# Opening of a window attention: narrow qk weights, keys in four chunks, idle matmuls between, and late weights loaded behind stages

### Which function is being tuned?

```python
def window_attention(x, wq, wk, wv, wo, go, bo):      # windows of 7x7 = 49 tokens, MID = 16
    Qw, Kw, Vw = to_win(conv(x, wq)), to_win(conv(x, wk)), to_win(conv(x, wv))
    attn = softmax(einsum('bci,bcj->bij', Qw, Kw) * MID ** -0.5, axis=-1)
    out = from_win(einsum('bij,bcj->bci', attn, Vw))
    return bn(conv(out, wo), go, bo, 1e-5)
x = window_attention(x, ...) + x
t = softmax(conv(x, wt, pad=1), axis=1)               # gate
x = silu(bn(conv(t, wp))) + x
# two depthwise and pointwise pairs with silu; three residual steps of two 3x3 convolutions;
# a 3x3 convolution with instance norm, masked 3x3 neighbour attention; a layer with a table function
```

### What does the change do?

- The qk weights are 64 columns wide instead of 128. Their product, in PSUM partitions 0 to 63, is copied to the four blocks of G by VectorE (two) and ScalarE (two) instead of VectorE alone (four).
- The keys come in four chunks of 4 windows (196 columns) in PSUM banks 0 to 3 instead of two chunks of 8. Three of them stand ahead of the first score group, the fourth behind it. Its four blocks are copied by ScalarE, while the other chunks are still shared with VectorE.
- The wv weights come in one transfer with the first half of the windows. Their copies into `kvz` are made by ScalarE (quadrants 0 and 1) and GpSimd (2 and 3), where ScalarE made all four.
- Idle matmuls: 10 instead of 7 at the start, 3 instead of 7 behind the qk product, and 1 new one ahead of the first scores.
- The weights of later stages are issued in three steps, behind the second subtraction of the softmax, behind the gate's transposition and behind the first pointwise convolution. The waits for three fixed tables are merged into one.

```diff
@@ -46,7 +46,8 @@
 TALL = 64 + TOK
-KVC = 8 * TOK
+KVC = GROUPS * TOK
+KV_BANKS = [0, 1, 2, 3]
@@ -222,8 +223,7 @@
                 at += w
-        qk_w = sb("qk_weights", [MID, 128 + 32])
-        wv_sb = sb("wv_quadrants", [128, MID])
+        qk_w = sb("qk_weights", [MID, 64 + 32])
         ident = sb("ident_sb", [128, 128])
@@ -252,7 +252,8 @@
-        xwin = sb("x_windows", [128, NWIN * TOK + 64 - TOK])
+        wv_x = sb("wv_and_x_windows", [128, MID + NWIN * TOK + 64 - TOK])
+        wv_sb, xwin = wv_x[:, 0:MID], wv_x[:, MID:]
         xp = sb("x_parity", [128, NPIX])
@@ -344,6 +345,12 @@
+        def key_block(k, b):
+            q = slice(32 * b, 32 * b + 32)
+            return (kvz[q, b, GROUPS * k:GROUPS * (k + 1), 0:TOK],
+                    psum[q, KV_BANKS[k], 0:KVC].rearrange("p (w t) -> p w t", t=TOK))
         def hidden(h, kind, first, n, chunk):
@@ -400,9 +407,9 @@
-        names = """in_qk in_wv in_xw0 in_xw1 in_ident in_vec in_xp in_tab in_ones in_fix
+        names = """in_qk in_xw0 in_xw1 in_ident in_vec in_xp in_fixed
             zero_first zero_g zero_kv zero_kv_pool zero_sx zero_maps
-            g_mm g_sb kv_mm kv_act kv_dve kv_v scaled xb kb_wide
+            g_mm g_sb kv_mm kv_act kv_dve kv_v kv_v_pool scaled xb kb_wide
             s_mm s_max s_sub s_exp s_v s_sum s_rec p_ready t_mm t_ev pv_mm pv_ev
@@ -424,17 +431,27 @@
             half = NWIN // 2 * TOK
-            sp.dma_start(xwin[:, 0:half], d["xw"][:, 0:half]).then_inc(S["in_xw0"], 16)
-            sp.dma_start(xwin[:, half:2 * half], d["xw"][:, half:]).then_inc(S["in_xw1"], 16)
+            sp.dma_start(wv_x[:, 0:MID + half], d["xw"][:, 0:MID + half]).then_inc(S["in_xw0"], 16)
+            sp.dma_start(xwin[:, half:2 * half], d["xw"][:, MID + half:]).then_inc(S["in_xw1"], 16)
             sp.dma_start(V[:, :], d["vec"]).then_inc(S["in_vec"], 16)
             sp.dma_start(x_pairs, d["xq"]).then_inc(S["in_xp"], 16)
-            for pk in PACKS:
-                sp.dma_start(pack_sb[pk][:, :], d["pack_" + pk]).then_inc(S["in_" + pk], 16)
-            sp.dma_start(ones_sb[:, :], d["ones"]).then_inc(S["in_ones"], 16)
-            sp.dma_start(ident16[:, :], d["fix"]).then_inc(S["in_fix"], 16)
-            sp.dma_start(tab_sb[:, :], d["tab"]).then_inc(S["in_tab"], 16)
+            def load(*names):
+                for pk in names:
+                    sp.dma_start(pack_sb[pk][:, :], d["pack_" + pk]).then_inc(S["in_" + pk], 16)
+            load("gate", "dw1", "prep")
+            sp.wait_ge(S["s_sub"], 2)
+            load("dw2", "w1", "w2")
+            sp.wait_ge(S["gt_ev"], 1)
+            load("c1", "mask", "c2")
+            sp.wait_ge(S["pw1_mm"], 1)
+            load("l3")
+            sp.dma_start(ones_sb[:, :], d["ones"]).then_inc(S["in_fixed"], 16)
+            sp.dma_start(ident16[:, :], d["fix"]).then_inc(S["in_fixed"], 16)
+            sp.dma_start(tab_sb[:, :], d["tab"]).then_inc(S["in_fixed"], 16)
@@ -457,6 +474,15 @@
             nc.gpsimd.memset(vb_sb[:, :, :, :, :], 0.0).then_inc(S["zero_sx"], 1)
+            pool.wait_ge(S["zero_kv"], 2)
+            pool.wait_ge(S["zero_kv_pool"], 2)
+            pool.wait_ge(S["zero_sx"], 3)
+            pool.wait_ge(S["in_xw0"], 16)
+            for b in (2, 3):
+                q = slice(32 * b, 32 * b + 32)
+                nc.gpsimd.tensor_copy(kvz[q, b, :, TOK:KVW], wv_sb[q, :].unsqueeze(1).to_broadcast([32, NWIN, MID])
+                                      ).then_inc(S["kv_v_pool"], 1)
+            pool.wait_ge(S["kv_v_pool"], 2)
@@ -552,23 +578,26 @@
             pe.wait_ge(S["zero_first"], 1)
-            idle(7, 3)
+            idle(10, 3)
             pe.wait_ge(S["in_qk"], 16)
-            nc.tensor.matmul(psum[:, 7, 0:32], qk_w[:, 0:128], qk_w[:, 128:160], start=True, stop=True
+            nc.tensor.matmul(psum[0:64, 7, 0:32], qk_w[:, 0:64], qk_w[:, 64:96], start=True, stop=True
                              ).then_inc(S["g_mm"], 1)
-            idle(7, 3)
+            idle(3, 3)
             pe.wait_ge(S["g_sb"], QUARTERS)
-            for k in range(2):
-                pe.wait_ge(S[f"in_xw{k}"], 16)
-                conv1(xwin[:, k * KVC:(k + 1) * KVC], G[:, :], k).then_inc(S["kv_mm"], 1)
+            def keys(k):
+                pe.wait_ge(S[f"in_xw{k // 2}"], 16)
+                conv1(xwin[:, k * KVC:(k + 1) * KVC], G[:, :], KV_BANKS[k]).then_inc(S["kv_mm"], 1)
-                pe.wait_ge(S["kv_act"], 2 * (i // 2 + 1))
-                pe.wait_ge(S["kv_dve"], 2 * (i // 2 + 1))
+                pe.wait_ge(S["kv_act"], 2 * (i + 1) if i < GROUPS - 1 else 2 * GROUPS + 2)
+                pe.wait_ge(S["kv_dve"], 2 * min(i + 1, GROUPS - 1))
                 if i == 0:
-                    pe.wait_ge(S["kv_v"], QUARTERS)
+                    pe.wait_ge(S["kv_v"], 2)
+                    pe.wait_ge(S["kv_v_pool"], 2)
                 if i == GROUPS - 1:
@@ -611,7 +640,12 @@
-            for i in range(GROUPS):
+            for k in range(GROUPS - 1):
+                keys(k)
+            idle(1, 7)
+            scores(0)
+            keys(GROUPS - 1)
+            for i in range(1, GROUPS):
                 scores(i)
...
@@ -1131,18 +1163,16 @@
             dve.wait_ge(S["g_mm"], 1)
-            for b in range(QUARTERS):
+            for b in (1, 3):
                 q = slice(32 * b, 32 * b + 32)
-                nc.vector.tensor_copy(G[q, q], psum[q, 7, 0:32]).then_inc(S["g_sb"], 1)
+                nc.vector.tensor_copy(G[q, q], psum[0:32, 7, 0:32]).then_inc(S["g_sb"], 1)
             dve.wait_ge(S["zero_kv"], 2)
             dve.wait_ge(S["zero_kv_pool"], 2)
-            for k in range(2):
+            for k in range(GROUPS - 1):
                 dve.wait_ge(S["kv_mm"], k + 1)
                 for b in (1, 3):
-                    q = slice(32 * b, 32 * b + 32)
-                    nc.vector.tensor_copy(kvz[q, b, 8 * k:8 * k + 8, 0:TOK],
-                                          psum[q, k, 0:KVC].rearrange("p (w t) -> p w t", t=TOK)
-                                          ).then_inc(S["kv_dve"], 1)
+                    dst, src = key_block(k, b)
+                    nc.vector.tensor_copy(dst, src).then_inc(S["kv_dve"], 1)
@@ -1505,7 +1535,6 @@
             act.dma_start(qk_w[:, :], d["qk"]).then_inc(S["in_qk"], 16)
-            act.dma_start(wv_sb[:, :], d["wv4"]).then_inc(S["in_wv"], 16)
@@ -1515,21 +1544,23 @@
-            act.wait_ge(S["in_wv"], 16)
-            for b in (0, 1, 2, 3):
+            act.wait_ge(S["zero_g"], 1)
+            act.wait_ge(S["g_mm"], 1)
+            for b in (0, 2):
                 q = slice(32 * b, 32 * b + 32)
-                if b < 2:
-                    act.wait_ge(S["zero_kv"], b + 1)
-                else:
-                    act.wait_ge(S["zero_kv_pool"], b - 1)
+                nc.scalar.copy(G[q, q], psum[32:64, 7, 0:32]).then_inc(S["g_sb"], 1)
+            act.wait_ge(S["in_xw0"], 16)
+            act.wait_ge(S["zero_kv"], 2)
+            for b in (0, 1):
+                q = slice(32 * b, 32 * b + 32)
                 nc.scalar.copy(kvz[q, b, :, TOK:KVW], wv_sb[q, :].unsqueeze(1).to_broadcast([32, NWIN, MID])
                                ).then_inc(S["kv_v"], 1)
-            for k in range(2):
+            act.wait_ge(S["zero_kv_pool"], 2)
+            for k in range(GROUPS):
                 act.wait_ge(S["kv_mm"], k + 1)
-                for b in (0, 2):
-                    q = slice(32 * b, 32 * b + 32)
-                    nc.scalar.copy(kvz[q, b, 8 * k:8 * k + 8, 0:TOK],
-                                   psum[q, k, 0:KVC].rearrange("p (w t) -> p w t", t=TOK)).then_inc(S["kv_act"], 1)
+                for b in (0, 2) if k < GROUPS - 1 else (0, 1, 2, 3):
+                    dst, src = key_block(k, b)
+                    nc.scalar.copy(dst, src).then_inc(S["kv_act"], 1)
...
```

More of the change, by code:

```diff
@@ L889, in _ @@
             idle(4, 6)
-            pe.wait_ge(S["in_ones"], 16)
+            pe.wait_ge(S["in_fixed"], 3 * 16)
             pe.wait_ge(S["nt_ev"], 1)
@@ L1020, in _ @@
             pe.wait_ge(S["in_l3"], 16)
-            pe.wait_ge(S["in_tab"], 16)
-            pe.wait_ge(S["in_fix"], 16)
             for u, (r0, nr) in enumerate(D_CHUNKS):
@@ L1864, in core_weights @@
     out = {"pack_" + pk: np.concatenate([parts[n] for n in names], 1) for pk, names in PACKS.items()}
-    out["qk"] = np.concatenate([np.tile(c11(L0["wk"]), (1, 4)), c11(L0["wq"])], 1)
-    out["wv4"] = np.tile(c11(L0["wv"]).T, (4, 1))
+    out["qk"] = np.concatenate([np.tile(c11(L0["wk"]), (1, 2)), c11(L0["wq"])], 1)
+    out["wv"] = np.tile(c11(L0["wv"]).T, (4, 1))
     brk = np.array(BREAKS, np.float16)
@@ L1920 @@
         img = x[image][:, ::-1] if flipped else x[image]
-        arrays = {"xw": windows(img), "xp": parity(img), "xq": row_pairs(img), **sides[flipped], **fixed}
+        weights = dict(sides[flipped])
+        arrays = {"xw": np.concatenate([weights.pop("wv"), windows(img)], 1), "xp": parity(img), "xq": row_pairs(img),
```

(1 more changed line is left out.)

### What does the profiler show before the change?

The page is one execution under the profiler, slowest core; times in us unless marked ns, Lnnn a source line. Parts: engine busy times, 40 slices in busy tenths (PEclk is TensorE's granted clock), DMA queues, the critical chain, the costliest instruction groups (busy, mean ns, idle before and its releaser), DMA issues.

```text
span 140.4 us, 3701 instructions; the slowest of 8 cores (138.7 to 140.4 us)
## 1 busy us (share of the span) xinstructions
PE 125.5 (89%) x1570; PEld 72.3 (52%) x1570; DVE 87.6 (62%) x212; ACT 70.3 (50%) x142; POOL 31.8 (23%) x48
## 2 busy tenths in 40 slices
PE   4996798999797979999999989999898999899970
PEld 2643566666343434444444867474367665355530
DVE  6289943074930057685884463786895974979960
ACT  4457870055364669875883044442212943886400
POOL 8709800000000000000000896200393006320000
PEclk9999999999999999999999999999999999999997
DMA  4999960000000000000000000000000000404001
GB/s 117 182 263 278 351 221 18 0 5 2 2 0 5 0 0 0 0 0 0 5 0 0 5 0 5 0 0 5 0 0 0 7 5 0 105 14 114 5 0 57
DMA packets 3983, 6.21 MB, mean 44 GB/s; under 512 B 880, under 2 KB 2752, under 8 KB 3968
## 3 DMA queue, kind: packets, MB, share of 16 engines
q1 hardware_dynamic: 3600, 5.57, 13.9%
q0 software_dynamic: 192, 0.40, 1.1%
q10 hardware_dynamic: 176, 0.02, 0.2%
HBM read 4.99 MB, written 0.20 MB: 37 GB/s over the span
## 4 chain that ended last, share of the span: by engine, by line
PE 76%; DVE 13%; ACT 3%; issue 3%; DMA 2%; DVEq 0%; ACTq 0%
PE psum L722 24%; PE psum L967 8%; PE psum L540 4%; PE psum L552 3%; PE psum L852 3%; PE psum L923 3%; PE psum L801 2%; PE psum L660 2%; DMA qk_weights<-qk 2%; PE psum L546 2%; PE psum L1061 2%; PE psum L1012 2%; PE psum L834 2%; PE psum L952 2%; PE psum L975 2%
## 5 line engine op out<-in xcount | busy, mean ns | idle before, releaser
L722 PE MATMUL psum<-keys_and_wv_then_pairs,w_w 128*64 128x392 f32 (+4 forms) x144 | 25.5, 506 | 1.3 <-DVE keys_and_wv_then_pairs L1261 1.1
L485 POOL TENSOR_SCALAR map_c<-keys_and_wv_then_pairs,vectors 32x392 f32<-32x392 f32 (+1 forms) x8 | 6.7, 836 | 60.9 <-DVE keys_and_wv_then_pairs L1298 60.3
L722 PEld LDWEIGHTS psum<-keys_and_wv_then_pairs,w_w 128*64 128x64 f32 x144 | 11.6, 135 | 14.5 <-issue 11.4
L552 PE MATMUL psum<-idle_zeros 128*128 128x256 bf16 x80 | 13.6, 299 | 1.0 <-DVE table_warmer L1126 1.0
L967 PE MATMUL psum<-reached,act_tables 128*32 128x392 f16 (+2 forms) x288 | 12.7, 306 | 0.5 <-DVE reached L1433 0.4
L722 PE MATMUL psum<-keys_and_wv_then_pairs,w_dw 128*64 128x336 f32 (+2 forms) x48 | 8.6, 506 | 2.2 <-DVE keys_and_wv_then_pairs L1232 1.1
L1284 DVE TENSOR_SCALAR keys_and_wv_then_pairs<-psum,vectors 64x392 f32<-64x392 f32 (+5 forms) x15 | 8.2, 548 | 2.3 <-PE psum L722 2.2
L552 PEld LDWEIGHTS psum<-idle_zeros 128*128 128x128 bf16 x80 | 7.4, 107 | 4.3 <-issue 2.1
L967 PEld LDWEIGHTS psum<-reached,act_tables 128*32 128x32 f16 x288 | 6.5, 96 | 5.8 <-DVE reached L1433 2.3
L1622 ACT ACTIVATE keys_and_wv_then_pairs<-psum,vectors 64x392 f32<-64x392 f32 (+5 forms) x15 | 7.8, 517 | 2.9 <-PE psum L722 2.7
L1636 ACT ACTIVATE keys_and_wv_then_pairs<-psum 64x392 f32<-64x392 f32 (+5 forms) x15 | 6.5, 434 | 4.5 <-PE psum L722 4.2
(11 more groups left out here) (212 smaller groups left out, 243.4 us busy)
## 6 DMA issues: line engine op xcount, KB each, us to landing
w_l<-pack_l SPq DMA_DIRECT2D x1, 768.0 KB, 12.1
w_dw<-pack_dw SPq DMA_DIRECT2D x2, 256.0 KB, 10.4
w_gate<-pack_gate SPq DMA_DIRECT2D x1, 464.0 KB, 8.9
x_windows<-xw SPq DMA_DIRECT2D x2, 196.0 KB, 3.2
x_parity<-xp SPq DMA_DIRECT2D x1, 392.0 KB, 5.2
near_products<-xq SPq DMA_DIRECT2D x1, 392.0 KB, 7.7
weighted<-argument SPq DMA_DIRECT2D x4, 98.0 KB, 2.9
weighted<-argument POOLq DMA_DIRECT2D x4, 98.0 KB, 3.0
```

Of the source, the lines that this page charges most:

```text
L485: nc.gpsimd.tensor_scalar(inner(PC, r0, nr)[at:at + 32], src[:, first:first + nr, 1 + q:1 + q + SIDE - 1:2], V[lanes, VCOL["vb"]:VCOL["vb" ...
L552: nc.tensor.matmul(psum[:, bk, 0:IDLE], zeros[:, 0:128], zeros[:, :], start=True, stop=True)
L722: mm = nc.tensor.matmul(psum[MAIN[h], bk, 0:n * SIDE], w[:, x, h, :], maps[h][:, span(h, first, n, entries), x:x + SIDE], start=(x == 0 an ...
```

### What were the times without the change?

| what | before |
|---|---|
| median of 3 runs | 141.96 us (141.78 to 142.6) |
| profiled execution, its time | 142.37 us |
| its span on the slowest core, core 6 (all cores) | 140.4 us (138.7 to 140.4) |
| mean granted TensorE clock, all cores | 0.993 to 1.000 |
| busy share of the span: PE, DVE, ACT, POOL | 89%, 62%, 50%, 23% |
| weight loads PEld | 52% |
| share of the chain that ended last: PE, DVE, ACT | 76%, 13%, 3% |
| DMA packets, bytes | 3983, 6.21 MB |

### Faster or slower?

New time over old: 0.9955, so close to no change.

The changed kernel took 141.45 us in the median of 9 runs (the kernel before, run beside it: 142.12 us). The ratio is 0.9955 with a 95% interval of 0.9936 to 0.9975: faster, but by 0.67 us, a third of the 1.9 us forecast, and outside the forecast range. Single runs in which the cores of one die were slowed, as one of 155.78 us here, are left out of all ratios and means.

The account below looks back on a forecast made before the run. The serial opening bounds the kernel through its first exponential. Gains there of 2.5 us at TensorE's full rate (two chances in three) or 0.8 us at half rate, with some later loss, made 1.9 us: 140.1 us, range 139.1 to 141.4.

Parts of the forecast that it names:

- 1.9 us forecast: Whole kernel: gain expected from weighing both TensorE rates, the full one at two chances in three, with some loss later.
- forecast range: Whole kernel: measured time predicted to lie between 139.1 and 141.4 us, around 140.1 us.
- What bounds the kernel: Opening until about 20 us: waits run in series, so only an earlier first exponential, before at 11.10 us, pulls the rest forward.
- The size of the opening's gain: First softmax exponential: near 8.6 us, 2.5 us earlier, at TensorE's full rate; near 10.3 us, 0.8 us earlier, at half rate.
- The two terms behind them: Between first scores, ending near 7.1 us, and exponential near 8.6: the last keys, then four ScalarE copies of 1.1 us.
- the sum: Full-rate opening: key chunks end near 6 us, scores near 7.1, ScalarE copies take 1.1, exponential starts near 8.6.
- The full rate of TensorE: TensorE in the opening: full rate expected near 5 to 6 us instead of about 9, at two chances in three.
- the two cases: TensorE in the opening: full rate, exponential 2.5 us earlier, two chances in three; half rate kept, 0.8 us earlier.
- The late weights are not on the path: Loads of later stages' weights: claimed to be off the path that sets the time, before and after the change.
- The way to a slower time: TensorE's full rate comes later, score groups and turns run at half rate plus four ScalarE copies: about 143 us; slower 0.06.

### Why was the prediction right in direction and wrong in size?

**The main cause.** The gain comes from the opening: the first exponential of the softmax starts 1.51 us earlier in the mean of the cores (9.37 instead of 10.88 us), and the first of VectorE's two last result copies ends 1.42 us earlier (135.06 instead of 136.48). It shrinks to 0.67 us in the time, because the time stands 0.3 us further behind the slowest core's span and, in the profiled execution, the output landed 0.37 us more slowly. The forecast was 1.9 us. So 0.4 us of the miss lie at the first exponential, 0.1 us between it and the last results, and 0.7 us behind them.

**What bounds the kernel: right in the main.** The forecast held that the opening runs in series and that only an earlier first exponential pulls the rest forward. Of 1.51 us there, 1.44 are left at the gate convolution and 1.42 at the last results. It does not hold in full: with the fourth key chunk moved ahead of the first scores, a further 0.24 us at the first exponential became only 0.12 us at the last results.

**The size of the opening's gain: wrong.** This is the step that failed first: a first exponential 2.5 us earlier with TensorE's full rate, 0.8 us without it. On the quickest core the first scores ended at 7.16 us (forecast 7.1), in part by luck: they began at 6.06 instead of 6.2 us and took 1.10 instead of 0.9 us. The two terms behind them were too small. The last key chunk took 0.54 us (0.33 in the sum), and the four ScalarE copies took 1.36 us (1.1 in the sum), 316 ns each and 340 from one to the next, since half the columns do not cost half the time (480 ns for 392 columns, 316 for 196). So the exponential came at 9.09 us and not at 8.6. Of the 2.5 us, 0.49 are lost there, 0.28 between the quickest core and the mean of the cores, and 0.22 because the forecast counted from the slowest core's 11.10 us while the mean was 10.88. With the fourth chunk ahead of the scores these copies no longer held the exponential: 8.63 us on the quickest core.

**The full rate of TensorE: right for most cores.** On seven of the eight cores all records of the first scores ran at the full rate (eight in 1.10 us), on core 6 they took 1.25 us. Before the change, 12 matmuls of the scores took 2.85 us on the cores that had the full rate from their start and up to 3.48 on those where it came within them. But when it came in the changed kernel differed from core to core: the six key records took 1.35 to 2.33 us. The time is that of the slowest core, so weighing the two cases by a mean was too kind. The profile's clock row reads 1.00 in both openings, the level of 2.4 GHz, and shows none of this; the durations do. The Trainium skill, "TensorE: Matmul & The Clock Gate", Part 1, says that a kernel's first matmuls run at the low clock and that their number varies from run to run. The 1.35 to 2.33 us agree with it, with a spread over the cores of one execution.

**"The late weights are not on the path": wrong.** It holds for the opening before: there issuing them in steps changed nothing (1.000, 0.9984 to 1.0016). With the new opening and all weights issued at the start, the kernel took 142.26 us, 1.006 of the time before. TensorE stood still for 0.51 to 1.03 us near 21.5 us on seven of eight cores, since its next 16 KB of instructions started only at about 20 us, behind the weights. With the weights issued in steps, as the change has it, they start at 14.8 to 19.1 us, and no core stops. The forecast looked at semaphores and landings of weights, and this wait has neither. The new opening brings it on in two ways: TensorE arrives some 1.4 us earlier, and the longer program ahead makes the block begin with the last matmul of the output projection, on which VectorE waits. In the kernel before it begins with the last of the idle matmuls behind the projection. With the old opening and all weights at the start that matmul came up to 0.23 us late on six of 32 cores, 1.3 to 1.5 us after the packet had ended, and no gate convolution was held up. The Trainium skill, "Runtime: NRT & Kernel Launch", section "Instruction fetch mechanics", says that an engine's instructions are fetched in 16 KiB blocks by a DMA queue of its own and that crossing a block is mostly hidden. TensorE's packets here have that size; the crossing was hidden in the kernel before, and with the quicker opening and all loads ahead it was not.

**What no step of the prediction had: the program's end.** Time less slowest span rose from 1.95 us (51 runs of the kernel before in two batches) to 2.27 us (8 runs). The change adds 5 instructions to GpSimd's stream, and with 5 instructions of waits that are long satisfied added to GpSimd in the kernel before it is 2.25 us (12 runs), with the same extra instruction packet of 8 KB behind the span. That is shown for this difference. The time itself does not resolve it: that kernel's ratio is 1.0004 (0.9984 to 1.0025). Why the end of the program needs 0.3 us for it, and whether it is the fetch itself, is only argued.

**What stays open: the landing.** In the profiled execution SyncE waited 2.21 us for the output in the mean of the cores, 1.85 before. Over the other profiled kernels it was 1.61 to 1.85 us with the old opening. With the new one it was 2.05 us with all weights at the start and 1.57 us with the fourth key chunk ahead of the scores. It does not look like an accident of one execution: the mean span of all cores over the runs of the changed kernel and of the one with the fourth chunk ahead, 138.45 and 137.85 us, lies within 0.1 us of their profiled executions. Issuing the late weights in steps, alone, did not slow it (1.81 us). The chip may have a part in it, as the kernel before has 139.22 us on one and 139.41 on another, and so may which cores write at the same time; neither was tried.

**The way to a slower time** was sought in a late full rate. That did not happen. The one that the runs showed was the instruction block, and the change's second half guards against it.

### What carries over to other kernels?

A step that is split into more chunks is to be priced by the measured duration of the small form, and each chunk by where its copies queue on the engine that evacuates it: four 316 ns copies behind the last chunk held up the whole softmax. When an engine's work moves forward in time, or its program grows, look at the instruction packets in the DMA lines: a bulk of weights issued ahead of them can starve the engine, and an idle stretch put down to "issue" between matmuls of one kind was its mark here. Read the time less the slowest span as a number of its own; it spread by only 0.02 to 0.04 us here and shows changes that a ratio of times cannot resolve.

### What was not expected of the hardware?

- An instruction block of 16 KB for TensorE, due at about 21.5 us, waited until 20 us behind weights, was usable 1.3 to 1.6 us after its packet's end, and stopped TensorE for 0.51 to 1.03 us.
- Five more GpSimd instructions midway in its stream lengthen the time behind the span from 1.95 to 2.25 us. With six more at the very end (and eight of ScalarE) 0.35 us appeared within the closing barrier instead.
- VectorE's first multiplication of the probabilities took 0.57 us on four cores of the changed kernel, 0.72 to 0.95 us on three, and 1.20 us on core 0, where it began while GpSimd worked on an instruction over 128x784 elements. Timeline of core 0:

```profile
10.82 0.91 POOL L495 TENSOR_SCALAR near_products<-near_products,vectors 128x784 f32<-128x784 f32 x1
...
10.94 1.20 DVE L1204 TENSOR_TENSOR scores<-scores,score_rows 113x392 f32<-113x392 f32 x1
```

and of core 6, where the same GpSimd instruction had ended before:

```profile
10.29 0.91 POOL L495 TENSOR_SCALAR near_products<-near_products,vectors 128x784 f32<-128x784 f32 x1
...
11.67 0.57 DVE L1204 TENSOR_TENSOR scores<-scores,score_rows 113x392 f32<-113x392 f32 x1
```

On core 0 the multiplication ends at 12.14 us, 0.41 us after GpSimd's instruction. The same holds over all eight profiled kernels: the multiplication took 0.59 us or more in 23 of 256 cases, each time it had begun while that instruction ran, and in 22 of them it ended 0.41 to 0.42 us after it. Where that instruction had 0.15 us or less to run, it took 0.57. So VectorE waits here for GpSimd's instruction to end; no run took that instruction away. Core 0 needed 13.51 us from the first exponential to the gate convolution, six others 13.07 to 13.10. In the kernel with the fourth key chunk ahead of the scores five cores needed 13.33 to 13.53 us, which took back half of what its opening had gained.
